# VectorE's compares on three groups of 172 columns, and the low-part subtraction in four pieces between them

### What does this kernel compute?

```python
e = jnp.stack([tbl_0[ids[:, 0]], ..., tbl_25[ids[:, 25]]], axis=1)      # 512 x 26 x 128, f32
combined = jnp.concatenate([dense_output[:, None, :], e], axis=1)       # 512 x 27 x 128
interactions = jnp.einsum('bfd,bgd->bfg', combined, combined)
iu, ju = jnp.triu_indices(27, k=1)
z = jnp.concatenate([dense_output, interactions[:, iu, ju]], axis=1)
h = jnp.concatenate([z, dense_output], axis=1)                          # 512 x 607
h = jnp.maximum(h @ W_top1 + b_top1, 0.0)                               # 512 neurons
h = jnp.maximum(h @ W_top2 + b_top2, 0.0)                               # 256 neurons
y = h @ W_top3
```

### What does the change do?

The ids of a table are laid out in three groups of 172 (516 with four unused columns), each group 176 columns from the next, both in HBM and in `ids_bc`; the compares on VectorE and the distances on ScalarE read the 516 through that view and write 516 contiguous columns. The matmuls read the first 512. The one subtraction of 8 chunks becomes four of 2 chunks, each giving `lo_done`, and they are put after compares 2, 3, 4 and 5; TensorE's low-part matmuls wait for them two chunks at a time, and `lo_done` counts four a table.

```diff
@@ -52,6 +52,15 @@
 DVE_CHUNKS = 6
 ACT_CHUNKS = CHUNKS - DVE_CHUNKS
 TABLE_CUT = 112
+
+
+SPLIT = 3
+SPLIT_IDS = 172
+SPLIT_PITCH = 176
+COMPARED = SPLIT * SPLIT_IDS
+
+
+LO_CHUNKS = 2
 
 
 TILES = BATCH // P
@@ -134,9 +143,9 @@
 
         w1_more = rows[:, TILES - 1].rearrange("p g d -> p (g d)")[:, 0:KTILES * NEURONS_1].rearrange(
             "p (k n) -> p k n", k=KTILES)
-        ids_bc = sb("ids_bc", [CHUNK_ROWS, BUFFERS, BATCH], I32)
-        distance = sb("distance", [CHUNK_ROWS, ACT_CHUNKS, BATCH])
-        onehot = sb("onehot", [CHUNK_ROWS, BUFFERS, CHUNKS, BATCH], F32R)
+        ids_bc = sb("ids_bc", [CHUNK_ROWS, BUFFERS, SPLIT * SPLIT_PITCH], I32)
+        distance = sb("distance", [CHUNK_ROWS, ACT_CHUNKS, COMPARED])
+        onehot = sb("onehot", [CHUNK_ROWS, BUFFERS, CHUNKS, COMPARED], F32R)
         fixed_t = sb("fixed_t", [P, FIXED, BATCH])
         feats = [sb(f"feats_{b}", [P, P * SLOTS]) for b in "ab"]
         z = sb("z", [P, TILES, KTILES, P])
@@ -225,6 +234,10 @@
 
             return gram[:, 2 * (t % 2) + n // 2, (n % 2) * P:(n % 2 + 1) * P]
 
+        def ids_seen(b):
+            split = ids_bc[:, b, :].rearrange("p (s i) -> p s i", s=SPLIT)
+            return split[:, :, 0:SPLIT_IDS]
+
         block = ctx.enter_context(nc.Block())
 
         @block.sync
@@ -234,8 +247,8 @@
             def load_table(v, b):
 
                 table = small_tables[bass.ds(BUFFERS * v + b, 1)].rearrange("o (p c) d -> (o p) c d", c=CHUNKS)
-                ids = ids_onehot[bass.ds(BUFFERS * v + b, 1), :].to_broadcast([CHUNK_ROWS, BATCH])
-                sp.wait_ge(lo_done[b], v + 1)
+                ids = ids_onehot[bass.ds(BUFFERS * v + b, 1), :].to_broadcast([CHUNK_ROWS, SPLIT * SPLIT_PITCH])
+                sp.wait_ge(lo_done[b], (CHUNKS // LO_CHUNKS) * v + CHUNKS // LO_CHUNKS)
                 sp.dma_start(table_raw[0:TABLE_CUT, b], table[0:TABLE_CUT]).then_inc(table_loaded[b], 16)
                 sp.dma_start(table_raw[TABLE_CUT:, b], table[TABLE_CUT:]).then_inc(table_loaded[b], 16)
                 sp.wait_ge(dve_onehot[b], v * DVE_CHUNKS + DVE_CHUNKS)
@@ -298,11 +311,11 @@
                         pe.wait_ge(dve_onehot[b], v * DVE_CHUNKS + DVE_CHUNKS + c + 1)
                     else:
                         pe.wait_ge(act_onehot[b], v * ACT_CHUNKS + ACT_CHUNKS + c - DVE_CHUNKS + 1)
-                    pe.matmul(gram[:, b, :], table_hi[:, b, c, :], onehot[:, b, c, :],
+                    pe.matmul(gram[:, b, :], table_hi[:, b, c, :], onehot[:, b, c, 0:BATCH],
                               start=(c == 0), stop=False)
-                pe.wait_ge(lo_done[b], v + 2)
                 for c in range(CHUNKS):
-                    last = pe.matmul(gram[:, b, :], table_lo[:, b, c, :], onehot[:, b, c, :],
+                    pe.wait_ge(lo_done[b], (CHUNKS // LO_CHUNKS) * (v + 1) + c // LO_CHUNKS + 1)
+                    last = pe.matmul(gram[:, b, :], table_lo[:, b, c, :], onehot[:, b, c, 0:BATCH],
                                      start=False, stop=(c == CHUNKS - 1))
                 last.then_inc(product_done[b], 1)
 
@@ -432,7 +445,7 @@
                 act.wait_ge(act_onehot[last_b], last_v * ACT_CHUNKS + 2 * ACT_CHUNKS)
                 for k in range(ACT_CHUNKS):
                     c = DVE_CHUNKS + k
-                    act.activation(distance[:, k, :], ids_bc[:, b, :], ACT.Abs, bias=minus_row_id[:, c:c + 1]
+                    act.activation(distance[:, k, :], ids_seen(b), ACT.Abs, bias=minus_row_id[:, c:c + 1]
                                    ).then_inc(act_distance[b], 1)
                 for k in range(ACT_CHUNKS):
                     act.wait_ge(act_distance[b], v * ACT_CHUNKS + k + 1)
@@ -524,7 +537,7 @@
         def _(dve):
             dve.memset(warm_up[:, :], 0.0).then_inc(warm_up_set, 1)
             for b in range(BUFFERS):
-                dve.sem_inc(lo_done[b], 1)
+                dve.sem_inc(lo_done[b], CHUNKS // LO_CHUNKS)
                 dve.sem_inc(dve_onehot[b], DVE_CHUNKS)
             dve.memset(w1_more, 0.0).then_inc(w1_more_cleared, 1)
             dve.wait_ge(consts_loaded, 16)
@@ -533,12 +546,26 @@
 
                 dve.wait_ge(product_done[b], v + 1)
                 dve.wait_ge(ids_bc_loaded[b], v * 16 + 16)
-                for c in range(DVE_CHUNKS):
-                    dve.tensor_scalar(onehot[:, b, c, :], ids_bc[:, b, :], row_id[:, c:c + 1], None, ALU.is_equal
+                def compare(c):
+                    dve.tensor_scalar(onehot[:, b, c, :], ids_seen(b), row_id[:, c:c + 1], None, ALU.is_equal
                                       ).then_inc(dve_onehot[b], 1)
+
+                def low_part(first):
+                    these = slice(first, first + LO_CHUNKS)
+                    dve.tensor_tensor(table_lo[:, b, these, :], table_raw[:, b, these, :],
+                                      table_hi[:, b, these, :].bitcast(F32), ALU.subtract).then_inc(lo_done[b], 1)
+
+                compare(0)
+                compare(1)
+                compare(2)
                 dve.wait_ge(hi_done[b], v + 1)
-                dve.tensor_tensor(table_lo[:, b], table_raw[:, b], table_hi[:, b].bitcast(F32), ALU.subtract
-                                  ).then_inc(lo_done[b], 1)
+                low_part(0)
+                compare(3)
+                low_part(2)
+                compare(4)
+                low_part(4)
+                compare(5)
+                low_part(6)
 
             def fixed_slots(t, first, count):
                 if t >= 2:
@@ -626,6 +653,15 @@
     return np.concatenate([np.eye(P), row, -row], axis=1).astype(np.float32)
 
 
+def onehot_ids(ids):
+
+    at = np.zeros((len(ONEHOT), SPLIT, SPLIT_PITCH), ids.dtype)
+    flat = np.zeros((len(ONEHOT), COMPARED), ids.dtype)
+    flat[:, 0:BATCH] = ids[:, ONEHOT].T
+    at[:, :, 0:SPLIT_IDS] = flat.reshape(len(ONEHOT), SPLIT, SPLIT_IDS)
+    return at.reshape(len(ONEHOT), SPLIT * SPLIT_PITCH)
+
+
 def mask_constant():
     mask = np.zeros((P, KTILES), np.int32)
     for kt, p, _, _, rows_a in pair_places():
@@ -658,7 +694,7 @@
     tower(
         nc,
         feed("ids_gathered_dram", by_partition),
-        feed("ids_onehot_dram", ids[:, ONEHOT].T),
+        feed("ids_onehot_dram", onehot_ids(ids)),
         feed("small_tables_dram", np.stack([np.asarray(inputs[f"tbl_{f}"]) for f in ONEHOT])),
         {f: feed(f"tbl_{f}_dram", np.asarray(inputs[f"tbl_{f}"])) for f in GATHERED},
         feed("dense_t_dram", dense.T),
```

### What does the profiler show before the change?

The page is one execution under the profiler, slowest core; times in us unless marked ns, Lnnn a source line. Parts: engine busy times, 40 slices in busy tenths (PEclk is TensorE's granted clock), DMA queues, the critical chain, the costliest instruction groups (busy, mean ns, idle before and its releaser), DMA issues.

```text
span 165.1 us, 3559 instructions
## 1 busy us (share of the span) xinstructions
PE 111.5 (68%) x1444; PEld 89.9 (54%) x1444; DVE 64.7 (39%) x148; ACT 75.8 (46%) x156; POOL 76.5 (46%) x72
## 2 busy tenths in 40 slices
PE   0019978989999871922111100899998999689994
PEld 0007545545875361911000000899998998489892
DVE  4026884688745839000200000249830264005611
ACT  3226587688799844000410000256375467626321
POOL 3777877887787778777777771000000000000000
PEclk9999999999999996595555555599999999959999
DMA  4994759567999841121121111000000000000000
GB/s 103 199 240 154 194 132 238 159 190 217 212 255 238 211 136 46 48 68 48 50 61 51 48 51 29 0 4 4 4 0 4 4 4 0 0 4 4 4 0 0
DMA packets 6218, 14.08 MB, mean 85 GB/s; under 512 B 1963, under 2 KB 2387, under 8 KB 6056
## 3 DMA queue, kind: packets, MB, share of 16 engines
q1 hardware_dynamic: 4028, 9.41, 21.9%
q0 software_dynamic: 2176, 4.46, 10.6%
HBM read 13.87 MB, written 0.00 MB: 84 GB/s over the span
## 4 chain that ended last, share of the span: by engine, by line
PE 36%; DMA 24%; issue 22%; DVE 10%; SPq 4%; ACT 3%; DVEq 0%; ACTq 0%
PE gram L335 21%; DMA ids_bc<-ids_onehot_dram 14%; DMA rows<-w_second_dram 10%; PE gram L348 9%; DVE onehot L537 4%; PE layer L361 3%; PE turned L316 2%; DVE table_lo L540 2%; DVE z L555 1%; ACT z L461 1%; PE layer L370 1%; ACT feats_b L454 1%; SPq L240 1%; SPq L239 1%; DVE feats_a L546 1%
## 5 line engine op out<-in xcount | busy, mean ns | idle before, releaser
L278 POOL DMA_INDIRECT rows<-tbl_dram,ids_sb x68 | 76.3, 1122 | 22.8 <-issue 20.4
L335 PE MATMUL gram<-feats_a 128*27 128x27 f32 x512 | 19.8, 200 | 31.9 <-issue 28.5
L555 DVE COPY_PREDICATED z<-mask_sb,gram 27x128 f32<-27x128 int32 (+1 forms) x64 | 17.8, 278 | 55.4 <-ACT z L461 40.9
L461 ACT ACTIVATE z<-gram 27x128 f32<-27x128 f32 (+1 forms) x64 | 16.3, 255 | 49.4 <-PE gram L335 34.2
L335 PEld LDWEIGHTS gram<-feats_a 128*27 128x27 f32 x512 | 17.2, 117 | 34.8 <-issue 30.9
L301 PE MATMUL gram<-onehot,table_hi 125*128 125x512 f32 x72 | 25.2, 471 | 14.1 <-issue 13.2
L537 DVE TENSOR_SCALAR onehot<-ids_bc,const_sb 125x512 fp32r<-125x512 int32 x54 | 22.7, 489 | 21.2 <-DMA ids_bc<-ids_onehot_dram 18.4
L301 PEld LDWEIGHTS gram<-onehot,table_hi 125*128 125x128 f32 x72 | 13.7, 199 | 23.8 <-issue 18.8
L305 PE MATMUL gram<-onehot,table_lo 125*128 125x512 f32 x72 | 18.8, 403 | 1.0 <-DVE table_lo L540 0.9
L305 PEld LDWEIGHTS gram<-onehot,table_lo 125*128 125x128 f32 x72 | 13.2, 190 | 6.6 <-DVE table_lo L540 3.4
L435 ACT ACTIVATE distance<-ids_bc,const_sb 125x512 f32<-125x512 int32 x18 | 12.0, 715 | 10.2 <-DMA ids_bc<-ids_onehot_dram 7.7
(11 more groups left out here) (21 smaller groups left out, 46.6 us busy)
## 6 DMA issues: line engine op xcount, KB each, us to landing
table_raw<-small_tables_dram SPq DMA_DIRECT2D x9, 448.0 KB
ids_bc<-ids_onehot_dram SPq DMA_DIRECT2D x9, 250.0 KB
rows<-tbl_dram,ids_sb POOLq DMA_INDIRECT x68
w<-w_first_dram SPq DMA_DIRECT2D x1, 1024.0 KB
w_sb<-w_dram SPq DMA_DIRECT2D x1, 512.0 KB
table_raw<-small_tables_dram SPq DMA_DIRECT2D x9, 52.0 KB
fixed_t<-dense_t_dram SPq DMA_DIRECT2D x1, 256.0 KB
rows<-w_second_dram SPq DMA_DIRECT2D x1, 128.0 KB
```

The lines of the kernel that those rows point to most:

```text
L278: pool.indirect_dma_start(rows[:, t, n, :], None, tables[f], bass.IndirectOffsetOnAxis(ap=ids_sb[:, t, n:n + 1], axis=0),).then_inc(rows_l ...
L335: last = pe.matmul(gram[STRIP * j:STRIP * j + SLOTS, 2 * (t % 2) + k, column * SLOTS:(column + 1) * SLOTS], vectors, vectors, start=True, ...
L461: last = act.activation(z_view(t, q, j), column_view(t, q, j, HALF), ACT.Copy)
L555: last = dve.copy_predicated(z_view(t, q, j), mask, column_view(t, q, j, 0))
```

### How long did it take before?

| | |
|---|---|
| median of three runs | 168.81 us |
| the profiled execution | 167.56 us |
| its span | 165.1 us |
| TensorE matmul busy | 111.5 us (68%) |
| VectorE busy | 64.7 us (39%) |
| ScalarE busy | 75.8 us (46%) |
| GpSimd busy | 76.5 us (46%) |

### What happened to the run time?

Run time went up by 13.4%.

The changed kernel takes 193.21 us (median of 10 runs, 189.51 to 195.68) against 169.64 us before (167.22 to 172.25): a ratio of 1.134, 95% interval 1.122 to 1.145. The profiled execution has a span of 191.2 us against 165.1 us, 26.1 us more.

The account below looks back on a forecast made before the run. The gathers' end was taken to set the kernel's: 168.8 us, minus 7 for less blocking, plus 0.5 for TensorE's later pairs, written as 162.5 us. The forecast was 162.8 us, 8 times in 10 between 160.3 and 168.8 us.

Parts of the forecast that it names:

- the compares stop blocking the gathers: One-hot loop: grouped compares should no longer block gathers if VectorE takes one element a cycle; 54 compares cost about 3.5 us.
- the price on VectorE: One-hot loop: compares take 0.61 us or more, tables 5.3 to 5.8 us instead of 3.7; loop ends some 5 us later.
- TensorE's slow stretch hangs on the gathers: TensorE until 104.04 us: a stall ending when the last gather has landed, so the gathers' end sets the kernel's.
- The other way that was feared: TensorE's slow stretch doesn't hang on gathers; only the later one-hot loop counts, 172.8 us; slower by over 1%: 0.16.
- The pace of one matmul in 0.7 us or slower: TensorE until 104.04 us: one matmul issued about every 0.7 us or slower, then 46 in 2.15 us.
- every stretched gather as time lost: GpSimd from 11.74 to 58.81 us: 30 gathers would take 37.5 us undisturbed, so 9.6 us are lost.
- about 6 small matmuls: TensorE's pairs start 4 to 5 us later, but inside the stall, costing under 0.5 us.
- term of -7 us: GpSimd's gathers: less blocking by compares and subtractions takes 7 us off the kernel's 168.8 us.

### Why was the prediction wrong?

The prediction was 162.8 us (160.3 to 168.8) with 0.76 on faster; the kernel takes 193.2 us.

**The main cause.** Indirect gathers that GpSimd issues one after another, every 1.25 us with nothing between, hold up the instructions of ScalarE, TensorE and SyncE. In the kernel before, VectorE's compares and its 1.22 us subtraction got in the gathers' way and kept them 1.57 us apart on average in the one-hot loop. The change removed most of that, and ScalarE then stood still for 38.9 us in the middle of the loop, until the first 51 gathers were done (the hole). The number that shows it: with one memset of 0.44 us put ahead of each gather, which makes the gathers themselves later, the changed kernel takes 158.61 us in place of 193.21 us, and ScalarE's hole is gone. With the memset ahead of the first 24 gathers only it took 177.06 us, and a hole of 22.6 us opened 12.9 us after the last gather that had one.

**Right: the compares stop blocking the gathers.** It was said, with an if, that compares on an odd number of groups run at the slower of VectorE's rates and leave GpSimd alone. A compare on three groups starts every 0.66 us in place of 0.41 us, and gathers beside it take 0.94 us. The 51st gather starts at 65.94 us in place of 77.36 us: the gathers' end was forecast 7 us earlier, this one is 11.4 us earlier. That is no test of the 7 us, as VectorE stood idle for some 31 us ahead of it (from 35.1 us on) and blocked nothing. The Trainium skill, SBUF — State Buffer, Who interferes with whom, says that a VectorE instruction with at most one SBUF input outside the two-port modes doesn't contend with GpSimd; the trace agrees, with the 0.94 us. The same section says that one with two SBUF inputs contends with a GpSimd instruction that reads SBUF, but infers that it doesn't hold up descriptor generation; here a gather, which reads its ids from SBUF, started 0.11 us into the 1.22 us subtraction and took 1.92 us in the kernel before, so a subtraction does hold up such a gather, and the measurement decides.

**Right: the price on VectorE.** 5.3 to 5.8 us a table were forecast; the changed kernel's first table takes 5.29 us (from 11.23 to 16.52 us). It costs nothing by itself: with the memsets the changed kernel (158.61 us) and the kernel before (157.84 us) agree within their spread.

**Right: TensorE's slow stretch hangs on the gathers.** It was read as a stall that ends when the last gather has landed. It ends a few microseconds after the last gather starts: at 98.62 us the gather and at 104.04 us TensorE before, at 125.94 and 129.75 us after, and the last stretch is 61 us both times. The other way that was feared, a stretch with a cause of its own, is refuted: with the memsets the kernel before drops to 157.84 us although its last gather starts 16.7 us later. The pace of one matmul in 0.7 us or slower, which the forecast read into the whole stretch, holds from about 80 us on; before that TensorE still does several at a time.

**The step that failed.** The prediction counted every stretched gather as time lost and gave about 7 us of it back to the kernel, and it took TensorE's stall as something of the pairs alone, in which a later start costs "about 6 small matmuls". The trace of the kernel before said otherwise: the stall begins at about 66 us, when VectorE's loop and its addition, and with them the stretching of gathers, are over. The question not asked was what the undisturbed gathers would do inside the loop. What they did was the 38.9 us hole. It seems that the stall feeds itself there: ScalarE stops; VectorE waits for its high part (37.30 us in the changed kernel) and so stretches no gather. This is read from the traces and not tested; it fits the spread of the kernel with the subtraction in pieces but the ids in one run, which took 171.13 us once and 186 to 192 us three times.

**The term that was missing.** GpSimd's last 17 gathers wait for `w1_summed`, which VectorE gives behind its loop. The prediction's term of -7 us let the gathers' end move forward as if only their own speed set it. In fact GpSimd waited 37.81 us for VectorE, and the last gather started 27.3 us later (125.94 against 98.62 us). TensorE's resumption moved by 25.7 us, and the whole span by 26.1 us. The sum itself has a slip: 168.8 - 7 + 0.5 is 162.3 us, not 162.5, and the 162.8 us forecast has no term for the rest; neither matters beside 26 us.

**Each half alone.** With three groups but one subtraction of 8 chunks the kernel took 188.01 us, with the subtraction in four pieces but the ids in one run 188.93 us. The first leaves one stretched gather in four (1.47 us apart on average over the first six of the loop), the second shortens every stretch (1.36 us apart over the first ten). Over the same gathers the kernel before has 1.57 us, and the kernels with the memset have 1.55 us or more, and none of these has the hole. At what distance it opens was not tested, and the kernel before may be near it: one of its seven runs beside these took 185.95 us.

### What carries over to other kernels?

A block that one engine suffers may be what lets the others live: before taking contention away, look for the stretches of the trace in which it is already absent (here 66 to 104 us of the kernel before) and see how the other engines fare there. An idle time "remote" or "issue" on several engines at once, which ends a few microseconds after another engine stops, may be one cause and not several; spacing that engine's instructions by a few tenths of a microsecond is a cheap test. When a chain is expected to end earlier, check each wait in its program against the new times of what gives it.

### What did the runs show of the hardware?

- Gathers of GpSimd started every 1.25 us, 0.94 us each, hold up other engines' instructions, though not without exception: with three groups and one subtraction ScalarE got through at 55.98 us, after 31.33 us, while the gathers went on. In the hole of the changed kernel most of SyncE's DMA issues take 0.69 us, where most in the one-hot loop of the kernel before take 0.24 to 0.33 us, and come 4.2 us apart or more:

```profile
40.57 0.69 SPq L257 DMA_DIRECT2D ids_bc<-ids_onehot_dram  x1
44.77 0.69 SPq L252 DMA_DIRECT2D table_raw<-small_tables_dram  x1
48.97 0.69 SPq L253 DMA_DIRECT2D table_raw<-small_tables_dram  x1
54.57 0.69 SPq L257 DMA_DIRECT2D ids_bc<-ids_onehot_dram  x1
```

- Under these gathers the matmuls of the pairs start in steps of about 0.7 us or multiples of it, several at a step at first and, from 80 us on in the kernel before, single ones (15 up to 103.34 us); once the gathers are done there is one in 0.04 us or so (103 in 4.42 us). At one gather in 1.55 us it is in between (471 in 42 us).
- The bytes fetched don't matter: with 64 or 128 rows a gather, in as many packets, the hole is 38.2 and 38.9 us.
- TensorE's granted clock is 0.54 of full speed in the hole (32 to 71 us), close to the lower of its two levels (1.2 of 2.4 GHz), after 1.00 from 11 to 22 us: it fell after TensorE had stood idle from 25.0 to 29.8 us, and in the last stretch it is 0.94 in both kernels. The lower mean clock of the changed kernel goes with the hole and is not its cause.
- The DMA share in the hole is low. From 22 to 71 us of the changed kernel it is 0.34, against 0.75 from 11 to 60 us of the kernel before, and of the two instruction queues q8 moves no packet between 22 and 71 us and q14 one (two each in the kernel before). So the stall is not a full set of DMA engines. Whether the engines waited for instructions that had not arrived, or for something else that a gather holds, stays open: the traces don't show what an engine's sequencer waits for.
- A compare of 516 columns on three groups starts every 0.66 us, one of 512 columns in a run every 0.41 us.
